# The second and third bf16 pieces of the next batch's queries and keys are made by GpSimd in the 2nd and 3rd attention

## The chip, the cores and the metric

The kernel runs on one core of one Trainium2 chip. The metric is the time of one execution on the device in microseconds (us), lower is better. The engines are TensorE (PE; its weight loads are listed as PEld), VectorE (DVE), ScalarE (ACT), GpSimd (POOL) and SyncE (SP), which here only issues DMAs. Each runs its own instruction stream in order; semaphores hold them together.

## The reference

Four layers run over a tensor of 4 batches of 512 tokens with 128 channels, each on the layer-normed input and with a residual sum:

```python
x = x + _L0_attn_ref(_layernorm(x), w_kv_down, w_kv_up, w_q, w_out)  # 16 heads of 64, causal
x = x + _L0_ffn_ref(_layernorm(x), ...)   # 16 heads of 8 with rotary positions, then 8 experts, top 2
x = x + _L1_attn_ref(_layernorm(x), Wq, Wk, Wv, Wo, bo)              # 16 heads of 8, causal
x = x + _L1_ffn_ref(_layernorm(x), w_gate, w_up, w_down)             # gated SiLU
```

The change touches the second attention (inside `_L0_ffn_ref`) and the third (`_L1_attn_ref`). Both compute softmax(q k^T / sqrt(8)) v per head, with a causal mask. In the second, queries and keys are first rotated: q = t * cos + turned(t) * sin.

## The kernel before, in words

**Exact products in bf16.** To multiply float32 queries and keys in bf16 matmuls, each is split into three bf16 pieces: the first is the value rounded to bf16, the second is the rest rounded, the third is the rest of the rest. The pieces of one batch (128 channels x 512 tokens, in the tile `piece`, index w = 0 for queries and 1 for keys) are spilled by SyncE to memory (`q_pieces`, 3 DMAs; `k_pieces`, 5 DMAs) and read back stacked (`QS`, `KS`): 72 rows per head, so that one matmul holds all products of pieces. SyncE's `spill` waits for `split` of the queries, issues 3, waits for `split` of the keys, issues 5, waits until all have landed, and `spill_and_stack` then restacks the four groups of four heads, each once the scores of that group are done (6 DMAs a group).

**Batches and steps.** The second attention consists of the stages B0 (operands of the first batch, beside the last batch of the first attention), B1 (a list of three stages, one per batch with a next batch) and B2 (the last batch). The third is C0, C1, C2 in the same way. One batch goes through 43 steps. There are 40 score tiles of 128x512, in 4 groups of 10; the causal layout packs blocks of 512, 384+128 and 256+256 columns. At step n the engines do:

- TensorE: the scores of tile n (L923), then the scores of a tile 15 further on for the row maxima (`max_scores`, L898 and L900; from step 25 on these are of the next batch and need its stacked keys), then what belongs to the next batch (transposes, the products `q`, `qr`, `k`, `kr`, L889), then the values (L963) of tiles 0 to 3, 4 to 7 and 8 to 9 of a group, each 3 steps after its last tile. These wait for `causal`, the count of selects done.
- ScalarE: the exponential of tile n into the ring `PS` (L1421).
- GpSimd: the affine select that zeroes the masked part of tile n (`only_earlier`, L801). At steps 0 and 2 it also makes the inverse root for the layer norm.
- VectorE: the row maxima of the tile 15 ahead (L1680, L1676), which frees one of the four `work` banks for TensorE; at steps 5, 15, 25 and 35 the maxima of a group are split into bf16 pieces (L1693 to L1696), turned by TensorE (L909) and copied into `QS` (L1704), which the scores of that group need; and the operands of the next batch.

The order within each engine is written out by hand, step by step; `step(...)` increments a semaphore and makes VectorE wait for its own instruction.

**The operands of the next batch on VectorE.** In the second attention `operand(s, b, step, w, k)` runs at steps 9 + 4w + k: k = 0 multiplies by cos and sin (L1891, L1893, out of PSUM), k = 1 adds the two into `qk`, which is the tile `H` (L1883), and makes the first piece (L1853), k = 2 makes the other two (`other_pieces`: L1856 subtracts, L1857 casts, L1858 subtracts). In the third attention `plain(s, b, step, w, k)` runs at steps 8 + 4w + k: k = 0 copies the product out of PSUM into `qk` (L2166) and makes the first piece, k = 1 the others. Queries and keys use the same `qk`, one after the other, and VectorE keeps the rest in `rot`.

## Time and profile before

| | |
|---|---|
| median of 3 runs | 1206.19 us (1205.05 to 1207.98) |
| the profiled execution | 1203.65 us |
| its span | 1201.9 us |
| instructions | 20143 |
| mean granted TensorE clock | 0.893 of full speed |
| second attention, batches with a next batch | three, from 543, 602 and 659 us |
| third attention, batches with a next batch | three, from 958, 1010 and 1062 us |

The span is the time from the first to the last instruction in the profile. A profile's time of an instruction runs from its start to its end as recorded; matmuls are pipelined, so their times overlap. "Idle before" is the engine's idle time ahead of an instruction and in angle brackets what ended it.

### The profile page before, as it was taken

To read this page: it belongs to the slowest core of one execution; us is meant where nothing else is said; L and a number is where in the kernel's file an instruction comes from. 1 tells how busy PE (TensorE), PEld (TensorE's weight loads), DVE (VectorE), ACT (ScalarE), POOL (GpSimd) and SP (SyncE) were. 2 spreads that over 40 slices of the span, in tenths; PEclk is the share of its full clock that TensorE was granted. 3 is DMA by queue.
4 is the path that set the end of the run, shared out by engine and by line. 5 is a ranking of instruction groups with operands and counts; after the bars stand their busy time and mean duration, and the time that the engine had idled before them with its cause. 6 is when DMAs were issued, how large, how long until landed. Compare 5 with 4: busy or idle time off the path is not lost.

```text
span 1201.9 us, 20143 instructions
## 1 busy us (share of the span) xinstructions
PE 971.8 (81%) x6268; PEld 642.4 (53%) x6300; DVE 892.8 (74%) x2282; ACT 585.6 (49%) x1036; POOL 529.9 (44%) x904
## 2 busy tenths in 40 slices
PE   5799989998999898867878788545942488898887
PEld 3377767776777676643434445224941245354434
DVE  3879978997799779968898988841214588898933
ACT  3367746774777465703545354513610145454642
POOL 2078728872887288902232332117226123232320
PEclk9799999999999999968898987666975589999999
DMA  5000000000000000560303130004314221313100
GB/s 143 1 1 2 1 1 1 0 0 1 0 0 0 18 1 14 116 164 14 100 15 102 28 105 28 0 10 49 66 44 115 52 74 41 89 40 88 35 9 26
DMA packets 60662, 47.97 MB, mean 40 GB/s; under 512 B 14332, under 2 KB 56992, under 8 KB 60576
## 3 DMA queue, kind: packets, MB, share of 16 engines
q1 hardware_dynamic: 57888, 42.40, 13.2%
q0 software_dynamic: 2688, 4.54, 2.5%
q8 instruction: 40, 0.66, 0.2%
q14 instruction: 46, 0.38, 0.1%
HBM read 33.70 MB, written 12.58 MB: 39 GB/s over the span
## 4 chain that ended last, share of the span: by engine, by line
PE 49%; DVE 33%; issue 10%; POOL 3%; ACT 2%; DMA 1%; another core or an unknown queue 0%; DVEq 0%; ACTq 0%; POOLq 0%
PE scores L927 8%; DVE MX L1680 8%; PE work L889 7%; PE values L949 7%; PE work L898 6%; PE values L963 4%; PE scores L923 3%; PE work L1074 3%; DVE sums L1727 3%; PE values L1273 2%; POOL G L836 2%; DVE QS L1704 2%; PE scores L928 2%; DVE MX L1676 2%; DVE yT L1723 2%
## 5 line engine op out<-in xcount | busy, mean ns | idle before, releaser
L1421 ACT ACTIVATE PS<-scores 128x512 f32<-128x512 f32 x320 | 187.1, 598 | 188.2 <-PE scores L923 185.5
L801 POOL TENSOR_SCALAR_AFFINE_SELECT PS<-PS 128x256 f32<-128x256 f32 (+1 forms) x320 | 121.5, 383 | 329.2 <-ACT PS L1421 327.1
L793 POOL TENSOR_TENSOR PL<-full,PH 128x512 fp32r<-128x512 f32 x160 | 205.7, 1286 | 29.9 <-POOL full L781 29.5
L1680 DVE TENSOR_REDUCE MX<-work 128x1 f32<-128x512 f32 (+2 forms) x384 | 177.0, 504 | 35.9 <-PE work L900 34.9
L898 PE MATMUL work<-KS,QS 72*128 72x512 bf16 (+3 forms) x512 | 151.8, 338 | 57.7 <-DVE MX L1680 24.5
L1396 ACT ACTIVATE full<-scores 128x512 f32<-128x512 f32 x160 | 95.5, 597 | 123.6 <-PE scores L928 67.3
L923 PE MATMUL scores<-QS,KS 108*128 108x384 bf16 (+3 forms) x512 | 134.7, 328 | 20.8 <-DVE QS L1704 15.7
L1672 DVE CUSTOM_DVE_ANT_0 work<-work,causal 128x128 f32<-128x128 f32 (+3 forms) x256 | 119.3, 502 | 28.2 <-PE work L898 26.3
L781 POOL TENSOR_SCALAR_AFFINE_SELECT PH<-PH 128x256 fp32r<-128x256 f32 (+1 forms) x160 | 60.7, 380 | 141.8 <-ACT PH L1397 141.1
L1727 DVE RECIPROCAL sums<-sums 128x128 f32<-128x128 f32 x128 | 120.5, 941 | 0.0
L898 PEld LDWEIGHTS work<-KS,QS 72*128 72x128 bf16 x512 | 54.1, 106 | 100.6 <-DVE MX L1680 30.9
L900 PE MATMUL work<-causal,identb 128*128 128x128 bf16 x512 | 107.5, 240 | 0.0
L927 PE MATMUL scores<-QH,latH 128*128 128x128 f32 (+3 forms) x256 | 95.5, 373 | 8.4 <-DVE VL L1809 6.4
L963 PE MATMUL values<-PS,VS 128*32 128x512 f32 (+3 forms) x1024 | 99.1, 491 | 0.2
L949 PE MATMUL values<-PH,VH 128*128 128x128 f32 (+3 forms) x256 | 93.1, 425 | 2.0 <-ACT yT L1413 1.8
L1397 ACT ACTIVATE PH<-scores 128x512 fp32r<-128x512 f32 x160 | 94.7, 592 | 0.0
L923 PEld LDWEIGHTS scores<-QS,KS 108*128 108x128 bf16 x512 | 43.6, 103 | 84.0 <-ACT PS L1421 36.1
L927 PE MATMUL scores<-QL,latH 128*128 128x128 f32 (+3 forms) x256 | 83.6, 327 | 0.0
L927 PE MATMUL scores<-QH,latL 128*128 128x128 f32 (+3 forms) x256 | 83.1, 325 | 0.0
L1723 DVE TENSOR_TENSOR yT<-yT,sums 128x128 f32<-128x128 f32 x128 | 76.8, 600 | 1.7
L949 PE MATMUL values<-PL,VH 128*128 128x128 f32 (+3 forms) x256 | 67.1, 323 | 3.0 <-POOL PL L793 2.9
L928 PE MATMUL scores<-MT,selb 128*128 128x384 bf16 (+3 forms) x224 | 67.5, 301 | 0.0
(208 smaller groups left out, 2045.2 us busy)
## 6 DMA issues: line engine op xcount, KB each, us to landing
QS<-q_pieces SPq DMA_DIRECT2D x96, 96.0 KB
KS<-k_pieces SPq DMA_DIRECT2D x96, 96.0 KB
k_pieces<-piece SPq DMA_DIRECT2D x40, 128.0 KB, 2.4
q_pieces<-piece SPq DMA_DIRECT2D x24, 128.0 KB, 2.4
W<-in_w SPq DMA_DIRECT2D x1, 2048.0 KB, 8.4
exp_out<-sums SPq DMA_DIRECT2D x8, 256.0 KB, 2.3
rows_home<-yT SPq DMA_DIRECT2D x4, 256.0 KB, 2.3
out<-X SPq DMA_DIRECT2D x4, 256.0 KB, 2.3
```

The lines of the kernel that those rows point to most:

```text
L793: nc.gpsimd.tensor_tensor(PL[:, n % P_RING, :], full[:, n % FULL_RING, :], PH[:, n % P_RING, :].bitcast(F32), ALU.subtract).then_inc(s.low ...
L801: nc.gpsimd.affine_select(blocks, blocks, [[0, blocks.shape[1]], [1, P]], ALU.is_ge, nought, base=0, channel_multiplier=-1).then_inc(s.cau ...
L898: last = pe.matmul(bank[:, c:c + w], q(h, i * P, (i + 1) * P), k(h, 0, w), start=True, stop=added)
L900: last = pe.matmul(bank[:, c + w - P:c + w], identb[:, :], causal[:, T - P:T], start=False, stop=True)
L923: last = pe.matmul(bank[:, c:c + w], passes[0][1](h, q0, q0 + P), passes[0][0](h, q0, q0 + w), start=True, stop=True)
L927: pe.matmul(bank[:, c:c + w], key(h, q0, q0 + P), q(h, q0, q0 + w), start=k == 0, stop=False)
L949: last = pe.matmul(pv[use % PV_BANKS][0:block.shape[1], T - w:T], block, part[:, n % P_RING, c:c + w], start=first, stop=final, skip_group ...
L963: last = pe.matmul(pv[g % PV_BANKS][row:row + COLS, T - w:T], VS[:, j, h, :], PS[:, slot, c:c + w], start=j == 0, stop=j == 2, skip_group_ ...
L1421: nc.scalar.activation(PS[:, n % PS_RING, :], st[n % ST_BANKS][:, :], ACT.Exp, scale=HD_S ** -0.5).then_inc(s.probs.sem, 1)
L1672: last = v.tensor_tensor_reduce(src[:, c:c + w], src[:, c:c + w], causal[:, T - w:T], 1.0, -3e38, ALU.add, ALU.max, MX[:, g % 2, i, h % GR ...
L1680: last = v.tensor_reduce(MX[:, g % 2, i, h % GROUP:h % GROUP + 1], src[:, c:c + w], AX_X, ALU.max, negate=True)
L1727: v.reciprocal(sums[:, p % 2, tokens], sums[:, p % 2, tokens]).then_inc(s.inverse.sem, 1)
```

## The change

`other_pieces` is moved to GpSimd for the three stages B1 and the three stages C1, for queries and keys. B0 and C0 keep the old code. GpSimd runs the new `other_pieces(s, w)` right after its select of step 8 + 4w + `lead`, with `lead` 2 in the second attention and 0 in the third. VectorE signals its first piece with the new semaphore `lead`, and before it writes `qk` for the keys it waits (`operand_taken`) until GpSimd has taken the queries. GpSimd keeps the rest in `sums`, which these stages don't use. The third piece increments `split`, on which SyncE's spill waits, as before.

```diff
+                self.lead, self.piece = tallies.get("lead"), tallies.get("piece")
...
-                    more = dict(step=steps + 3 * GROUPS + last_steps * (b > 0), pieces=GROUPS)
+                    more = dict(step=steps - 6 + 3 * GROUPS + last_steps * (b > 0), pieces=GROUPS, lead=2, piece=4)
...
+            def other_pieces(s, w):
+
+                pool.wait_ge(s.lead.sem, s.lead.at(0, w + 1))
+                rest = sums[:, w, :]
+                nc.gpsimd.tensor_tensor(rest, qk, piece[:, w, 0, :], ALU.subtract).then_inc(s.piece.sem, 1)
+                pool.wait_ge(s.piece.sem, s.piece.at(0, 2 * w + 1))
+                nc.gpsimd.tensor_copy(piece[:, w, 1, :], rest).then_inc(s.piece.sem, 1)
+                pool.wait_ge(s.piece.sem, s.piece.at(0, 2 * w + 2))
+                nc.gpsimd.tensor_tensor(piece[:, w, 2, :], rest, piece[:, w, 1, :], ALU.subtract).then_inc(s.split.sem, 1)
+
-            def stage(phases, norms, following, last_norms, last_norm_step, beside=None):
+            def stage(phases, norms, following, last_norms, last_norm_step, beside=None, lead=0):
                 _, loop, last = phases
                 if last.low is None:
                     for s in loop:
-                        attention(s, 0, s, norms, NORM_STEP)
+                        def pieces(n):
+                            for w in range(2):
+                                if n == OPERAND_STEP + 4 * w + lead:
+                                    other_pieces(s, w)
+
+                        attention(s, 0, s, norms, NORM_STEP, pieces)
...
-            stage((B0, B1, B2), 2, M0, 0, NORM_STEP, first_routing)
+            stage((B0, B1, B2), 2, M0, 0, NORM_STEP, first_routing, lead=2)
...
+            def leading_piece(s, w):
+
+                v.tensor_copy(piece[:, w, 0, :], qk).then_inc(s.lead.sem, 1)
+
+            def operand_taken(s, w):
+
+                if w > 0:
+                    dve.wait_ge(s.piece.sem, s.piece.at(0, 2 * w - 1))
+
...
-            def operand(s, b, step, w, k):
+            def operand(s, b, step, w, k, on_gpsimd):
...
+                    if on_gpsimd:
+                        operand_taken(s, w)
                     step(v.tensor_tensor(qk, rot[:, 0, :], rot[:, 1, :], ALU.add))
-                    first_piece(step, w)
-                if k == 2:
+                    if on_gpsimd:
+                        leading_piece(s, w)
+                    else:
+                        first_piece(step, w)
+                if k == 2 and not on_gpsimd:
                     other_pieces(s, b, step, w)
...
-            def plain(s, b, step, w, k):
+            def plain(s, b, step, w, k, on_gpsimd):
...
                     s.work.wait_ready(dve, b, name)
+                    if on_gpsimd:
+                        operand_taken(s, w)
                     v.tensor_copy(qk, bank(s, name)[:, :]).then_inc(free(s, name), 1)
                     s.work.wait_copied(dve, b, name)
-                    first_piece(step, w)
-                else:
+                    if on_gpsimd:
+                        leading_piece(s, w)
+                    else:
+                        first_piece(step, w)
+                elif not on_gpsimd:
                     other_pieces(s, b, step, w)
```

## Rows read from the trace of the kernel before

**Rows 1.** The page's totals: busy us (share of the span) xinstructions of each engine.

```profile
PE 971.8 (81%) x6268; PEld 642.4 (53%) x6300; DVE 892.8 (74%) x2282; ACT 585.6 (49%) x1036; POOL 529.9 (44%) x904
```

**Rows 2.** Instructions of `piece` on VectorE: ns min/median/max, first and last start.

```profile
L1856 DVE TENSOR_TENSOR rot<-H,piece x16: 680/682/898, 474.3 to 1082.0; 128x512 f32<-128x512 f32 x16
L1857 DVE CAST piece<-rot x16: 426/428/562, 475.1 to 1082.7; 128x512 bf16<-128x512 f32 x16
L1858 DVE TENSOR_TENSOR piece<-rot,piece x16: 691/693/1701, 475.6 to 1083.3; 128x512 bf16<-128x512 f32 x16
```

**Rows 3.** Windows: us, busy PE, PEld, DVE, ACT, POOL, granted clock, DMA share, GB/s.

```profile
556.00:574.00 18.00, 13.92 (x104) 6.83 (x103) 17.33 (x36) 7.22 (x13) 5.37 (x12) 0.97 0.09 25
574.00:580.50 6.50, 6.50 (x37) 2.90 (x37) 4.14 (x8) 1.88 (x4) 0.99 (x3) 0.51 0.58 159
1024.00:1038.00 14.00, 10.10 (x83) 4.56 (x75) 13.46 (x31) 5.82 (x10) 4.04 (x10) 0.99 0.28 76
```

**Rows 4.** Timeline of TensorE, second attention: start us, us, engine, line [idle before].

```profile
564.09 0.22 PE L900 MATMUL work<-causal,identb 128*128 128x128 bf16 x1
...
568.33 0.64 PE L963 MATMUL values<-PS,VS 128*32 128x512 f32 x4
...
573.91 0.40 PE L898 MATMUL work<-KS,QS 72*128 72x256 bf16 x1 [2.66 <-DVE yT L1743]
```

**Rows 5.** The chain of waits, same batch: start us, us, what.

```profile
571.88 0.70 DVE piece L1858
```

**Rows 6.** Timeline of VectorE, same batch of the second attention.

```profile
561.89 0.43 DVE L1853 CAST piece<-H 128x512 bf16<-128x512 f32 x1
...
563.03 0.68 DVE L1856 TENSOR_TENSOR rot<-H,piece 128x512 f32<-128x512 f32 x1
...
565.54 0.68 DVE L1676 TENSOR_REDUCE MX<-work 128x2 f32<-128x512 f32 x1
...
568.71 0.43 DVE L1853 CAST piece<-H 128x512 bf16<-128x512 f32 x1
...
569.78 0.16 DVE L1693 TENSOR_SCALAR MS<-MX 128x16 bf16<-128x16 f32 x1
...
570.49 0.90 DVE L1856 TENSOR_TENSOR rot<-H,piece 128x512 f32<-128x512 f32 x1
```

**Rows 7.** SyncE and TensorE in that batch; then TensorE's waits on KS.

```profile
572.60 3.10 SPq L656 DMA_DIRECT2D k_pieces<-piece  x5
...
582.75 0.39 PE L898 MATMUL work<-KS,QS 72*128 72x512 bf16 x1
...
  DMA KS<-k_pieces: 0.3, 1
```

**Rows 8.** Timelines of the third attention's second batch: GpSimd, VectorE, TensorE, SyncE.

```profile
1021.91 0.41 POOL L801 TENSOR_SCALAR_AFFINE_SELECT PS<-PS 128x256 f32<-128x256 f32 x1 [0.31 <-ACT PS L1421]
...
1024.17 0.43 DVE L1853 CAST piece<-H 128x512 bf16<-128x512 f32 x1
...
1026.54 0.64 PE L963 MATMUL values<-PS,VS 128*32 128x256 f32 x8
...
1044.13 0.38 PE L898 MATMUL work<-KS,QS 72*128 72x512 bf16 x1
...
1032.89 3.10 SPq L656 DMA_DIRECT2D k_pieces<-piece  x5
```

**Rows 9.** GpSimd by line: count, busy us, mean ns, idle before.

```profile
L793 POOL TENSOR_TENSOR PL<-full,PH 128x512 fp32r<-128x512 f32 x160 | 205.7, 1286 | 29.9 <-POOL full L781 29.5
...
L801 POOL TENSOR_SCALAR_AFFINE_SELECT PS<-PS 128x256 f32<-128x256 f32 x192 | 82.1, 429 | 155.1 <-ACT PS L1421 153.3
L801 POOL TENSOR_SCALAR_AFFINE_SELECT PS<-PS 128x128 f32<-128x128 f32 x128 | 39.5, 312 | 174.0 <-ACT PS L1421 173.7
```

**Rows 10.** VectorE by line, 60 to 500 us (first two), 540 to 718 us (last).

```profile
L1693 DVE TENSOR_SCALAR MS<-MX 128x16 bf16<-128x16 f32 x15 | 8.2, 543 | 0.0
L1883 DVE TENSOR_TENSOR H<-rot 128x512 f32<-128x512 f32 x2 | 3.3, 1634 | 0.0
...
L1883 DVE TENSOR_TENSOR H<-rot 128x512 f32<-128x512 f32 x6 | 4.1, 679 | 0.0
```

More of the change, by code:

```diff
@@ L565, in small_phases @@
             stacks = {f"stack{g}": (16 * STACK_READS, 0) for g in range(GROUPS)}
-            stage = Stage.first(tag, work, norms=norms, step=(steps + 3, 0), pieces=(1, 0), split=(2, 0), spilt=(spills, 0),
+            stage = Stage.first(tag, work, norms=norms, step=(steps + 3, 0), pieces=(1, 0), lead=(0, 0), piece=(0, 0), split=(2, 0), spilt=(spills, 0),
                                 **{k: (0, starts.get(k, 0)) for k in core}, **stacks)
@@ L573, in small_phases @@
                 if b < B - 1:
-                    more = dict(step=steps + 3 * GROUPS + last_steps * (b > 0), pieces=GROUPS)
+                    more = dict(step=steps - 6 + 3 * GROUPS + last_steps * (b > 0), pieces=GROUPS, lead=2, piece=4)
                     work = small_names(own, small_following(products), ["v"])
                 else:
-                    more = dict(step=3 * (GROUPS - 1) + 2 * last_steps, pieces=GROUPS - 1, var=0, rstd=0, normed=0, split=0,
+                    more = dict(step=3 * (GROUPS - 1) + 2 * last_steps, pieces=GROUPS - 1, lead=0, piece=0, var=0, rstd=0, normed=0, split=0,
                                 spilt=0, **{f"stack{g}": 0 for g in range(GROUPS)})
@@ L1905, in before_second @@
                         if n == SECOND_OPERAND_STEP + 4 * w + 1 + k:
-                            operand(B0, 0, b_step, w, k)
+                            operand(B0, 0, b_step, w, k, False)
             attention(A2, 0, step, 1, before_second, None)
@@ L1944, in following @@
                             if n == OPERAND_STEP + 4 * w + 1 + k:
-                                operand(s, 0, step, w, k)
+                                operand(s, 0, step, w, k, True)
                 attention(s, 0, step, GROUP, own, following)
@@ L2175, in _ @@
             for w in range(2):
-                plain(C0, 0, c_step, w, 0)
-                plain(C0, 0, c_step, w, 1)
+                plain(C0, 0, c_step, w, 0, False)
+                plain(C0, 0, c_step, w, 1, False)
             for b in range(1, B):
@@ L2194, in following @@
                             if n == OPERAND_STEP + 4 * w + k:
-                                plain(s, 0, step, w, k)
+                                plain(s, 0, step, w, k, True)
                 attention(s, 0, step, GROUP, own, following)
```

## Prediction

> **What bounds the kernel now.** I read the engine totals first: TensorE is busy for 81% of the span, VectorE for 74%, GpSimd for 44% [rows 1]. An average says nothing of the stretches that the change touches, so next came the rows of the instructions that move: each of the three VectorE lines ran 16 times, from 474.3 to 1083.3 us [rows 2]. The first batch of each small attention keeps the old code (4 of the 16); six batches, with queries and keys each, make 12 runs of three instructions that move.
>
> Then the windows of one batch of either attention. In 556 to 574 us VectorE is busy 17.33 of 18 us and TensorE 13.92; in 1024 to 1038 us it is 13.46 of 14 against 10.10 [rows 3]. So VectorE is the bound where the pieces are made. Behind it, in 574 to 580.5, TensorE is busy all of the time at a mean granted clock of 0.51, nearly the lower of its two levels (1.2 against 2.4 GHz), right after it stood idle for 2.66 us [rows 3, 4]. In the chain of waits the keys' third piece ends at 572.58, with no slack before it [rows 5].
>
> Last I followed what comes after the pieces. SyncE issues the five spills of the keys' pieces at 572.60, then the restacking; TensorE's first product for the next batch (128x512, at 582.75) waited 0.3 us for the stacked keys [rows 7]. From the third piece to that product are 10.2 us of transfers. **This transfer path stands just behind VectorE as a second bound.** In the third attention it starts at 1032.89 and is through at about 1043.1; TensorE gets to its product at 1044.13 [rows 8], 1.0 us later.
>
> **What goes from VectorE.** The three instructions take 0.68 + 0.43 + 0.69 = 1.80 us at their medians [rows 2], some 1.87 with the gaps between them; the keys' run, whose first took 0.90, goes from 570.49 to 572.57, 2.08 us [rows 5, 6]. A batch loses 3.95 us of VectorE, six batches 23.7 us. VectorE's one new wait, before the keys overwrite the shared buffer, is for GpSimd's first subtraction of the queries, done some 1.5 us after their first piece (561.89); the keys' first piece starts at 568.71 [rows 6], and even 1.9 us sooner this is long past: no cost.
>
> **What comes to GpSimd.** The subtractions have 128x512 elements; the nearest row is the subtraction of the first attention, 1286 ns [rows 9]. There is no GpSimd cast in the trace. From below, the affine select grows from 0.31 to 0.43 us from 128 to 256 elements, which makes 0.66 at 512; from above stands the two-input 1.29 [rows 9]. I take 0.66, since a cast walks one input like the select. The wait for the own instruction before costs 29.5/160 = 0.18 us, twice. One run is 1.29 + 0.66 + 1.29 + 0.36 = 3.6 us (to 4.2 with the slow cast), against 1.9 to 2.1 on VectorE: 43 us over 12 runs, on an engine that has the room. The question is where it stands in the queue.
>
> **The keys in the second attention.** VectorE's removed queries' run would put the keys' first piece 1.87 us earlier, but TensorE is not that early: the maximum that VectorE reduces at 565.54 was ready only at 564.3 [rows 4, 6]. That leaves about 1.1 us: the piece is done at 568.0 instead of 569.14. GpSimd is through with the queries' run (562.3 + 3.6 = 565.9) and its three late selects by 567, so it starts at once and ends at 571.7, against 572.57. **The key spill starts 0.9 us earlier, and the next batch's first product with it**; with a cast of 1.29 it is 0.3 us. I take 0.9 us for each of the three batches: whatever VectorE gains more than this waits there. The late selects done by 567 are in time for the values that started at 568.33 [rows 4].
>
> **Where both meet.** A VectorE instruction with two SBUF inputs, or a scale or cast from SBUF to SBUF, is longer beside a GpSimd subtraction: the rotation's sum took 1634 ns in the first attention against 679 in the second, the same shape; the tiny scale that opens the split of the maxima 543 against 160; one third piece 1701 against 693 [rows 2, 6, 10]. The new keys' run on GpSimd (568.0 to 571.7) lies on exactly the four tiny split instructions that start at 569.78 now [rows 6]. From below they lose 0.4 us (the scale's excess), from above the rest of one subtraction, the cast and one more subtraction, 0.7 + 0.66 + 1.3 = 2.7. I take 1.5, the middle, as no row shows them in this place. Of the 3.95 us, 1.1 can't be had (TensorE late) and 1.5 go here: 1.4 is left, still more than the 0.9 that the transfers allow; at 2.7 it would be 0.2.
>
> The Trainium skill, SBUF — State Buffer, section "SBUF: two separate sides", says that VectorE and GpSimd take turns at one pair of ports, and that whichever starts first keeps it for its whole instruction. The trace agrees: 1634 is 679 and most of a 1286.
>
> **The queue in the third attention.** GpSimd takes the queries' run after select 8, done at 1022.32, and first waits for VectorE's piece, done at 1024.60: 2.3 us in which select 9 would have been made. The run ends at 1028.2; VectorE's next cast may slip in, so select 9 is done at 1028.7 to 1029.1. TensorE's values of tiles 8 and 9 start at 1026.54 now [rows 8]. **TensorE stands still for 2.2 to 2.6 us**, in its order, with the next maxima behind it, and VectorE runs out of them: the 1.9 us that it saved on the queries are gone. The keys' run then goes from about 1030.1 to 1033.7 and holds select 13 and its values in the same way; the key spill starts at 1033.7 against 1032.89, which uses 0.8 of the 1.0 us of slack. Of the keys' 2.0 us on VectorE up to 1.0 may be left at the next batch's first product; at worst it is 1.0 lost. I take 0.1 us for each of the three batches. (In the second attention the run stands after select 10, and VectorE's piece comes 1.5 us after it, not 2.3.)
>
> **The sum.** 3 x 0.9 + 3 x 0.1 = 3.0 us. The profiled execution took 1203.65 us (its span of 1201.9 and 1.75 around it) and becomes 1200.65. The median of the runs shown lies 2.54 us above the profiled one: 1203.2 us.
>
> **Rivals.**
> 1. *The freed time comes through.* If the split is hardly stopped and the transfers take less than 10.2 us once TensorE is earlier, a batch gains up to 3.95. For: VectorE is busy 96% of its window [rows 3]. Against: TensorE's 0.3 us wait for the stacked keys is already there. The whole is 23.7 us, 1182.5; half, likelier within this case, 1194. Chance 0.15.
> 2. *GpSimd's queue makes it slower.* TensorE's new idle time in the third attention is as long as the 2.66 us after which its clock stood at 0.51 for 6.5 us [rows 3, 4]. If it falls here too, the next four steps (3.5 us of TensorE work) take up to 3 us more, and half of that is won back where a later low stretch goes: 1.5 us lost in each batch of the third attention. It decides once select 9 is done later than 1028.5. With nothing won in the second attention the time is 1206.2 + 4.5 = 1210.7; the slow cast (0.6 us in six batches) makes it 1214. Chance 0.22.
> 3. *Nothing to be seen.* The keys' third piece is no earlier than VectorE's was (a slower cast, or GpSimd stopped by VectorE), and the third attention comes out even: 1206. Chance 0.25.
> The forecast itself has 0.38.
>
> **How the numbers follow.** The forecast's own range is 1200 to 1206. Faster means here by over 0.2% (2.4 us), about what a measurement can tell. Two thirds of the forecast lie beyond that, one third within. Faster is 0.25 + 0.15 = 0.40; the same 0.13 + 0.23 = 0.36; slower 0.22 + 0.02 = 0.24. The range takes the likelier half of rival 1 and most of rival 2: 1195 to 1211.
>
> **What would show it.** Right: 12 runs on GpSimd of 3.4 to 4.2 us; in the second attention a key spill up to 1 us earlier and a wait of TensorE for the stacked keys of about 1 us in each batch; in the third, TensorE waiting over 2 us for select 9 in each batch; VectorE's split instructions above 0.16 us beside the new runs. Wrong: no such wait in the third attention (then up to 2 us more per batch are won there), a key spill later than now in the second (then nothing is won there), or no wait for the stacked keys (then the cap on the gain is not the transfers).

## The result, and the profile after

The changed kernel took 1192.71 us (median of 4 executions, 1189.70 to 1196.05), the kernel before, on the same chip, 1207.09 (4, 1205.05 to 1209.71). The ratio is 0.988, with a 95% interval of 0.9845 to 0.9916. **It is 14 us faster**; the prediction was 3 us, and 1192.71 lies below the range of 1195 to 1211. The profiled execution took 1189.70 us, its span is 1188.0 against 1201.9: the same 14 us, so the two traces may be laid beside each other.

First the totals of the changed kernel, as in [rows 1], then its chain of waits by engine:

```profile
PE 958.2 (81%) x6300; PEld 642.1 (54%) x6300; DVE 874.5 (74%) x2246; ACT 583.9 (49%) x1036; POOL 559.0 (47%) x940
...
PE 50%; DVE 26%; issue 10%; POOL 6%; DMA 4%; ACT 2%; SPq 2%; DVEq 0%; POOLq 0%; ACTq 0%
```

The kernel before had this chain:

```profile
PE 49%; DVE 33%; issue 10%; POOL 3%; ACT 2%; DMA 1%; another core or an unknown queue 0%; DVEq 0%; ACTq 0%; POOLq 0%
```

VectorE lost 18.3 us of work and 7% of the chain; GpSimd gained 29.1 us and 3% of it, and DMA and SyncE's queue 5%. What left VectorE's part of the chain is now waited for at GpSimd and at transfers.

The moved instructions, which answer to [rows 2] (ns min/median/max, first and last start):

```profile
L1873 DVE CAST piece<-H x12: 427/427/637, 562.4 to 1065.5; 128x512 bf16<-128x512 f32 x12
L821 POOL TENSOR_TENSOR sums<-H,piece x12: 1150/1153/1158, 562.9 to 1066.7; 128x512 f32<-128x512 f32 x12
L823 POOL CAST piece<-sums x12: 609/609/650, 564.1 to 1067.9; 128x512 bf16<-128x512 f32 x12
L825 POOL TENSOR_TENSOR piece<-sums,piece x12: 1152/1157/1176, 564.8 to 1068.6; 128x512 bf16<-128x512 f32 x12
```

All 12 runs are there, and each step of them is cheaper than I took it: 1.15 us a subtraction (not 1.29), 0.61 the cast (not 0.66).

**Where the 14 us are.** I mark the start of each batch by ScalarE's copy of the values' input into `VS`, which both kernels make once per batch. The windows between these marks, first the kernel before (us, busy PE, PEld, DVE, ACT, POOL, granted clock, DMA share, GB/s): the three batches of the second attention that prepare a next one, the three of the third, their sum, and what follows.

```profile
538.99:715.59 176.60, 146.41 (x1164) 77.17 (x1164) 152.39 (x389) 80.62 (x140) 52.23 (x126) 0.90 0.21 57
...
956.87:1009.25 52.38, 47.29 (x365) 23.91 (x364) 44.19 (x107) 27.77 (x48) 15.83 (x41) 0.85 0.23 62
1009.25:1061.63 52.38, 45.20 (x381) 24.22 (x380) 45.93 (x111) 26.89 (x47) 15.85 (x41) 0.93 0.26 66
1061.63:1112.80 51.17, 44.00 (x381) 23.29 (x380) 45.78 (x111) 26.58 (x47) 15.94 (x41) 0.97 0.24 65
956.87:1112.80 155.93, 136.49 (x1125) 71.42 (x1124) 135.89 (x329) 81.23 (x141) 47.61 (x123) 0.92 0.24 65
...
1112.80:1201.90 89.10, 71.86 (x488) 39.90 (x486) 49.41 (x141) 39.57 (x66) 18.91 (x44) 1.00 0.08 23
```

The changed kernel:

```profile
539.36:709.24 169.88, 144.23 (x1165) 77.90 (x1165) 142.36 (x371) 80.34 (x140) 65.83 (x144) 0.91 0.22 59
...
950.92:998.73 47.81, 40.44 (x365) 21.66 (x364) 41.10 (x101) 27.24 (x48) 20.90 (x47) 0.98 0.25 68
998.73:1048.37 49.64, 42.67 (x381) 24.53 (x380) 42.83 (x105) 26.51 (x48) 20.99 (x47) 0.97 0.26 70
1048.37:1097.45 49.08, 41.39 (x381) 23.25 (x380) 42.73 (x105) 26.38 (x48) 21.40 (x47) 1.00 0.26 68
950.92:1097.45 146.53, 124.50 (x1125) 69.44 (x1124) 126.65 (x311) 80.13 (x142) 63.28 (x141) 0.98 0.26 69
...
1097.45:1188.00 90.55, 73.29 (x488) 41.06 (x486) 49.43 (x141) 39.55 (x66) 18.50 (x44) 0.98 0.08 23
```

The second attention gives 6.7 us, the third 9.4. The start is 0.4 later, the stretch of the experts between them 0.4 longer (241.68 against 241.28), and the last stretch 1.45 longer: -6.7 - 9.4 + 0.4 + 0.4 + 1.4 = -13.9, the difference of the spans. The prediction had -2.7 and -0.3. One number in these rows was not in its sum at all: the granted clock of the third attention rose from 0.92 to 0.98.

**The clock, batch by batch.** The trace keeps a record of the granted clock; it is either full (2.4 GHz) or half (1.2 GHz). I cut it at the same marks. A cell is the batch's length and, in brackets, the part of it at the half clock, in us. "Before, again" is a stage with the old code in a kernel that changes only the other attention (`e1_second_only`, `e2_third_only`); "after, again" is the changed kernel once more (`e11_after_again`).

| | 2nd att., 1 | 2 | 3 | 3rd att., 1 | 2 | 3 |
|---|---|---|---|---|---|---|
| before | 61.07 (13.7) | 58.32 (10.2) | 57.21 (10.2) | 52.38 (16.1) | 52.38 (6.8) | 51.17 (3.4) |
| before, again | 61.31 (13.7) | 58.66 (10.2) | 57.52 (10.2) | 51.00 (8.1) | 52.53 (6.8) | 51.23 (3.4) |
| after | 59.31 (10.2) | 55.69 (10.2) | 54.88 (10.2) | 47.81 (2.0) | 49.64 (3.4) | 49.08 (0.0) |
| after, again | 59.86 (10.2) | 55.47 (10.2) | 54.97 (10.2) | 47.74 (1.9) | 49.73 (3.4) | 49.15 (0.0) |
| change in that attention only | 60.11 (10.2) | 55.68 (10.2) | 54.98 (10.2) | 49.56 (4.5) | 48.39 (0.0) | 50.40 (3.4) |

Cells of one code and one batch give the price of the half clock. Batch 2 of the third attention is 48.39 without it and 49.64 with 3.4 us of it, batch 3 is 49.08 without and 50.40 with 3.4: **0.37 to 0.39 us lost per us**. Batch 1 has a dearer pair: 47.81 and 49.56 reach the queries' first piece at the same 12.25 us after the mark, and then only the second has 3.4 us of half clock: 0.51 per us. What lies at the entry of batch 1, where the half clock of the experts' stretch runs on, costs less: 52.38 against 51.00 for 8.0 us, 0.17 per us. In the second attention the same price can't be carried over: see `e12_spill_again`, where it costs nothing.

The third attention has 26.3 us of half clock before and 5.4 after. Of the 20.9 less, 7.2 are at the entry (1.2 us) and 13.7 inside the batches (5.1 to 5.3 us; by the dearest pair, 0.51, it is 7.0). **So 6.3 to 8.2 of its 9.4 us are the clock, and 1.2 to 3.1, or 0.4 to 1.0 a batch, the freed time.** This is an estimate, and it rests on one or two traced executions of each code. The second attention has 3.4 us less, all in batch 1, worth 0 to 1.5. In its batches 2 and 3, with the same 10.2 us before and after, the gains are 2.63 and 2.33, clean of it in amount.

The end explains itself in the same way. The last stretch holds the same code in all kernels: 89.10 us before with hardly any half clock (0.3 us, at its very end), 90.55 after with 3.4 (1103.1 to 1106.6). The Trainium skill, TensorE: Matmul & The Clock Gate, under "Terms", puts the penalty at the throttled time times one half. The rows here give 0.37 to 0.45 in most places, 0.51 in one batch, 0.17 at an entry and nothing in one batch, so mostly less; TensorE also waits for others in that time, but no run here shows that this is the reason.

**The steps, batch 3 of each attention,** where both kernels reach the first piece of the queries at the same time after the mark (from the timelines of VectorE, SyncE and TensorE, us after the mark; `e4_early_spill` comes below):

| | queries' piece | keys' piece | key spill | first product with stacked keys | batch ends |
|---|---|---|---|---|---|
| 2nd, before | 18.60 | 25.45 | 29.34 | 39.71 | 57.21 |
| 2nd, after | 18.61 | 23.99 | 27.65 | 37.79 | 54.88 |
| 3rd, before | 13.53 | 19.28 | 22.38 | 33.66 | 51.17 |
| 3rd, after | 13.52 | 17.10 | 21.45 | 32.00 | 49.08 |
| 3rd, `e4_early_spill` | 13.52 | 17.10 | 17.77 (first piece) | 30.17 | 47.68 |

The third attention's row of before holds 3.4 us of half clock at 1089.0 us, behind the spill, so its product and end are about 1.3 us late by that alone. Now the timeline of the changed kernel, second attention's first batch (start us, us, engine, line, idle before), against [rows 6] and [rows 7]:

```profile
562.88 1.16 POOL L821 TENSOR_TENSOR sums<-H,piece 128x512 f32<-128x512 f32 x1 [1.65 <-DVE piece L1873]
564.10 0.61 POOL L823 CAST piece<-sums 128x512 bf16<-128x512 f32 x1
564.79 1.16 POOL L825 TENSOR_TENSOR piece<-sums,piece 128x512 bf16<-128x512 f32 x1
...
568.54 1.15 POOL L821 TENSOR_TENSOR sums<-H,piece 128x512 f32<-128x512 f32 x1 [1.48 <-DVE piece L1873]
568.97 0.75 DVE L1709 TENSOR_SCALAR MS<-MX 128x16 bf16<-128x16 f32 x1
569.96 0.47 DVE L1711 CAST MS<-MR 128x16 bf16<-128x16 f32 x1
571.69 3.12 SPq L657 DMA_DIRECT2D k_pieces<-piece  x5
581.59 0.39 PE L914 MATMUL work<-KS,QS 72*128 72x512 bf16 x1 [1.49 <-DMA KS<-k_pieces]
```

A run takes 562.88 to 565.95, 3.07 us: the steps follow each other within 0.06 to 0.08 us, where I had put 0.18 twice. From the spill to the first product are 9.9 us, and TensorE waits 1.49 for it: the transfer path is the bound there. In the second and third batch of that attention it waits 0.49 and 0.52. The tiny scale that took 0.16 us in [rows 6] takes 0.75, as it starts inside the subtraction and ends at 569.72, just behind that one's end at 569.69. The Trainium skill, SBUF — State Buffer, section "SBUF: two separate sides", has VectorE wait for the whole of a GpSimd instruction that has the shared ports; the trace agrees.

The third attention's second batch, against [rows 8]:

```profile
1013.66 0.43 DVE L1873 CAST piece<-H 128x512 bf16<-128x512 f32 x1
1014.17 1.15 POOL L821 TENSOR_TENSOR sums<-H,piece 128x512 f32<-128x512 f32 x1 [2.37 <-DVE piece L1873]
1017.18 1.34 POOL L802 TENSOR_SCALAR_AFFINE_SELECT PS<-PS 128x256 f32<-128x256 f32 x4
1017.65 0.64 PE L979 MATMUL values<-PS,VS 128*32 128x256 f32 x8 [1.55 <-POOL PS L802]
1021.87 1.07 PE L979 MATMUL values<-PS,VS 128*32 128x512 f32 x8 [0.85 <-POOL PS L802]
1031.28 0.39 PE L914 MATMUL work<-KS,QS 72*128 72x512 bf16 x1 [0.82 <-DMA KS<-k_pieces]
```

TensorE waits for select 9, then for select 13, then for the keys, each of which is new. The waits of the third attention as a whole (us in total, times, longest) say that it is so in every batch:

```profile
PE values L979 <- POOL PS L802: 6.9, 6, 1.6
...
PE work L914 <- DMA KS<-k_pieces: 4.2, 3, 1.7
```

### The profile page after: what moved, and what is told of

It reads as the page before. It is cut to its first block, busy times and chain, and to the rows that moved or that the text cites. A ratio compares the mean times of both kernels' runs of the same rounds, so it can differ in the third digit from the quotient of the medians.

```text
span 1188.0 us, 20154 instructions
## 1 busy us (share of the span) xinstructions
PE 958.2 (81%) x6300; PEld 642.1 (54%) x6300; DVE 874.5 (74%) x2246; ACT 583.9 (49%) x1036; POOL 559.0 (47%) x940
## 4 chain that ended last, share of the span: by engine, by line
PE 50%; DVE 26%; issue 10%; POOL 6%; DMA 4%; ACT 2%; SPq 2%; DVEq 0%; POOLq 0%; ACTq 0%
PE scores L943 8%; PE work L905 8%; PE values L965 7%; DVE MX L1696 5%; PE work L914 5%; PE values L979 4%; PE work L1090 3%; DVE sums L1743 3%; PE scores L944 3%; PE scores L939 3%; POOL G L852 2%; PE values L1289 2%; DVE yT L1739 2%; DVE QS L1720 2%; DMA KS<-k_pieces 2%
## 5 line engine op out<-in xcount | busy, mean ns | idle before, releaser
L802 POOL TENSOR_SCALAR_AFFINE_SELECT PS<-PS 128x256 f32<-128x256 f32 (+1 forms) x320 | 115.9, 370 | 267.5 <-ACT PS L1437 265.7
L914 PE MATMUL work<-KS,QS 72*128 72x512 bf16 (+3 forms) x512 | 146.3, 327 | 48.6 <-DMA KS<-k_pieces 24.5
L939 PE MATMUL scores<-QS,KS 108*128 108x384 bf16 (+3 forms) x512 | 131.4, 321 | 22.8 <-DVE QS L1720 17.9
L1688 DVE CUSTOM_DVE_ANT_0 work<-work,causal 128x128 f32<-128x128 f32 (+3 forms) x256 | 119.4, 502 | 29.3 <-PE work L914 27.3
L916 PE MATMUL work<-causal,identb 128*128 128x128 bf16 x512 | 104.2, 235 | 0.0
L979 PE MATMUL values<-PS,VS 128*32 128x512 f32 (+3 forms) x1024 | 95.5, 475 | 7.1 <-POOL PS L802 7.0
L944 PE MATMUL scores<-MT,selb 128*128 128x128 bf16 (+3 forms) x256 | 80.3, 314 | 0.0
```

Source lines behind the costliest of these rows:

```text
L802: nc.gpsimd.affine_select(blocks, blocks, [[0, blocks.shape[1]], [1, P]], ALU.is_ge, nought, base=0, channel_multiplier=-1).then_inc(s.cau ...
L914: last = pe.matmul(bank[:, c:c + w], q(h, i * P, (i + 1) * P), k(h, 0, w), start=True, stop=added)
L939: last = pe.matmul(bank[:, c:c + w], passes[0][1](h, q0, q0 + P), passes[0][0](h, q0, q0 + w), start=True, stop=True)
L944: last = pe.matmul(bank[:, c:c + w], selb[:, h % GROUP, :], MT[:, g % 2, q0:q0 + w], start=False, stop=True)
L979: last = pe.matmul(pv[g % PV_BANKS][row:row + COLS, T - w:T], VS[:, j, h, :], PS[:, slot, c:c + w], start=j == 0, stop=j == 2, skip_group_ ...
L1688: last = v.tensor_tensor_reduce(src[:, c:c + w], src[:, c:c + w], causal[:, T - w:T], 1.0, -3e38, ALU.add, ALU.max, MX[:, g % 2, i, h % GR ...
```

## The experiments

In each diff the lines of the changed kernel (for `e9_before_filler` the kernel before) come first. Every kernel was timed in 3 rounds beside the kernel before; the medians of the latter lie between 1207.3 and 1208.1. Single executions differ by more than these medians: those of the kernel before go from 1198.99 to 1216.23 us, and the traced ones of `e1_second_only` (1196.18) and `e3_third_lead1` (1188.97) are the lowest of their ten. So each total is read from medians, and each trace only batch by batch.

**Which attention gives what.** `e1_second_only` and `e2_third_only` make the change in one attention. The lines are those of the first; the other has `"c"` and turns the second attention's calls off.

```diff
+                    moved = tag == "b"
...
-            stage((C0, C1, C2), 1, F0, 1, NORM_STEP)
+            stage((C0, C1, C2), 1, F0, 1, NORM_STEP, moved=False)
...
-                                plain(s, 0, step, w, k, True)
+                                plain(s, 0, step, w, k, False)
```

> The change in the second attention alone. Caps theory (the transfers of the keys end a batch's gain in the second attention; in the third the gain is VectorE's freed time less TensorE's stalls for the held selects, plus a stretch at the low clock level that goes): the three batches lose 1.8 + 2.6 + 2.3 = 6.7 us as in the changed kernel, ratio about 0.9945. Rival (the two attentions gain the same, what is freed on VectorE is what is won): half of the change, about 7 us as well. The two part in the next run and in the waits: the first wants a wait for the stacked keys of 1 us or more in each batch of the second attention.

> The change in the third attention alone. Caps theory: 4.6 + 2.7 + 2.1 = 9.4 us in its three batches, less some 1 us given back behind them, ratio about 0.993, and the low clock stretches at the end of the pieces (6.8, 3.4 and 3.4 us before) gone. Rival: 7 us, 0.994, the clock as before. My prediction had 0.3 us for this part.

Measured: 1202.85 us, ratio 0.9958 (0.9926 to 0.9989), for the second alone; 1199.92, ratio 0.9946 (0.9907 to 0.9984), for the third alone. The two gains, 4.5 and 7.4 us, add up to 11.8, and the intervals hold the 14.4 of the whole. Both attentions gain; that the third would come out even (0.3 us in all) is refuted. Their windows are rows two and five of the table above.

**Is the stall for select 9 the price in the third attention?** `e3_third_lead1` puts GpSimd's run behind select 9.

```diff
-            stage((C0, C1, C2), 1, F0, 1, NORM_STEP)
+            stage((C0, C1, C2), 1, F0, 1, NORM_STEP, lead=1)
```

> The changed kernel, but in the third attention GpSimd makes the pieces one step later, behind selects 9 and 13, on which TensorE's values wait. Caps theory: both stalls of TensorE (1.55 and 0.85 us in a batch) go, but the keys' transfers start no sooner, and TensorE already waits 0.8 us for them: 0 to 1.5 us won in all, about 1192, the wait for the stacked keys up by 1 us or more in each batch. Rival (TensorE's stalls for the selects are on the path all the way): 2.4 us in each of three batches, 7 us, about 1185.

Measured: 1194.02 us, ratio 0.9888 (0.9846 to 0.993), the same as the changed kernel. TensorE's wait for the selects is gone, and this is what its waits of the third attention have in its place (us in total, times, longest):

```profile
PE work L914 <- DMA KS<-k_pieces: 5.4, 3, 2.4
```

The wait for the selects was 6.9 us, and the wait for the keys grew by 1.2, less than the 1 us per batch that was expected. Batch 3, with no half clock in either kernel, takes 48.68 us against 49.08, and its first product with stacked keys is as much earlier (31.59 against 32.00 after the mark). So the two stalls of that batch, 2.1 us, cost 0.4: they were real, and most of them stood in front of the transfers.

**Are the transfers the bound?** `e4_early_spill` lets SyncE spill each piece as soon as it is made, rather than all three behind the last.

```diff
+            def early_spill(s, b):
...
+                for w, home in enumerate((q_pieces, k_pieces)):
+                    at = [(s.lead, w + 1), (s.piece, 2 * w + 2), (s.split, w + 1)]
+                    for k, (tally, n) in enumerate(at):
+                        sp.wait_ge(tally.sem, tally.at(b, n))
+                        for place in range(k, home.shape[1], PIECES):
+                            sp.dma_start(home[:, place], piece[:, w, k, :]).then_inc(s.spilt.sem, 16)
...
+                sp.wait_ge(s.spilt.sem, s.spilt.at(b, s.spilt.per))
...
-                spill(s, b)
+                early_spill(s, b)
```

> The changed kernel, but SyncE spills each piece as soon as it is made (the first and its copy, the second and its copy, the third), in both attentions where GpSimd makes them; after the third piece of the keys one DMA is issued, not five, 2.5 us less. Caps theory: TensorE's wait for the stacked keys (1.5 us in a batch of the second attention, 0.8 in one of the third) goes: 4 to 7 us less than the changed kernel, 1186 to 1189. Rival (VectorE is the bound after the pieces too): the wait goes, the time stays within 1 us of 1193.

Measured: 1184.88 us (1183.08 to 1186.90), ratio 0.9798 (0.9732 to 0.9864), 7.8 below the changed kernel. No product of the next batch waits for its keys any more. Its windows of the third attention:

```profile
951.02:997.41 46.39, 40.31 (x365) 21.53 (x364) 41.27 (x101) 27.27 (x48) 20.90 (x47) 0.98 0.26 70
997.41:1045.08 47.67, 41.20 (x381) 23.16 (x380) 42.91 (x105) 26.41 (x47) 21.39 (x47) 1.00 0.28 73
1045.08:1092.76 47.68, 41.41 (x381) 23.19 (x380) 42.92 (x105) 26.42 (x47) 21.41 (x47) 1.00 0.28 72
```

Batch 3, at the full clock in both, goes from 49.08 to 47.68. In the table of steps, the first product comes 1.83 us earlier and the end 1.40: 0.4 us of the wait for the keys was made up behind it anyway (in the changed kernel too, from product to end 17.08 us against 17.51 of before). The transfers are shown to be a bound. Not all of the 7.8 us is theirs: the two attentions also hold 10.7 us less of half clock (and the stretch between them 7.3 more; it is 2.7 longer). The selects' stalls, 6.5 us in all, are still there.

**Both together.** `e5_lead1_and_spill` has the edits of `e3_third_lead1` and `e4_early_spill`.

> Both of the last two edits: GpSimd's pieces behind selects 9 and 13 in the third attention, and each piece spilled as soon as it is made. Caps theory: with the transfers out of the way the stalls for the selects come to count in the third attention, up to 2.4 us in each of three batches on top of the early spill: 1180 to 1186. Rival: no more than the early spill alone.

Measured: 1186.59 us, ratio 0.9821 (0.9774 to 0.9868): not better than the early spill alone, which the expectation missed. Its windows of the third attention:

```profile
950.28:995.59 45.31, 40.33 (x365) 21.35 (x364) 41.30 (x101) 27.30 (x48) 20.86 (x47) 0.99 0.27 72
995.59:1046.61 51.02, 45.87 (x381) 25.64 (x380) 43.24 (x105) 26.71 (x48) 20.97 (x47) 0.90 0.26 68
1046.61:1096.07 49.46, 44.70 (x381) 25.28 (x380) 43.16 (x105) 26.68 (x48) 20.97 (x47) 0.93 0.25 68
```

Batch 1 gains the 1.1 us that the stalls were worth (45.31 against 46.39, hardly any half clock in either). Batches 2 and 3 have 10.2 and 6.8 us of half clock against none, and are 3.35 and 1.78 longer. What the later run wins was lost to the clock in this execution. That the later run on GpSimd brings the half clock is not shown: the early spill alone, traced again (`e12_spill_again`), has 6.8 and 3.4 us of it there too.

**What the pieces still cost on GpSimd.** In `e6_no_pieces` nobody makes pieces 2 and 3, so its output lacks them; the first piece releases the spill, and the queries' first piece lets VectorE overwrite `qk`.

```diff
-                                if n == OPERAND_STEP + 4 * w + lead:
+                                if False:
...
-                v.tensor_copy(piece[:, w, 0, :], qk).then_inc(s.lead.sem, 1)
+                v.tensor_copy(piece[:, w, 0, :], qk).then_inc(s.split.sem, 1)
...
-                    dve.wait_ge(s.piece.sem, s.piece.at(0, 2 * w - 1))
+                    dve.wait_ge(s.split.sem, s.split.at(0, w))
```

> The second and third pieces of the six moved batches are not made by anyone (left out; the first piece signals the spill): VectorE is relieved as in the changed kernel, GpSimd carries nothing, the keys' transfers start 3 us sooner. Caps theory: all that stood in the way is gone, so 12 to 25 us less than before beyond the 14 of the change is the most that any placing of the pieces can give; I expect 1178 to 1184. Rival (the change already gives all of VectorE's freed time): within 2 us of 1193.

Measured: 1176.32 us, ratio 0.9733 (0.9686 to 0.978), a little below what was expected. The pieces cost 16.4 us on GpSimd. Batch 3 of the third attention, without half clock, takes 45.87: 3.2 less than in the changed kernel, and 1.8 less than with the early spill. So 1.4 of the 3.2 are the transfers' start, about 1.1 the stalls (`e5_lead1_and_spill`), and the rest, some 0.7, is not taken apart further; the shared ports are the candidate.

**Is it VectorE's freed time at all?** `e7_twice` keeps GpSimd's pieces and has VectorE do two subtractions and a cast of the same sizes besides, into tiles that nobody reads.

```diff
+            def once_more(step, w):
...
+                step(v.tensor_tensor(rot[:, 0, :], qk, MT[:, 0, :], ALU.subtract))
+                step(v.tensor_copy(MT[:, 1, :], rot[:, 0, :]))
+                step(v.tensor_tensor(MT[:, 0, :], rot[:, 0, :], MT[:, 1, :], ALU.subtract))
...
+                if k == 2 and on_gpsimd:
+                    once_more(step, w)
```

> The changed kernel, but VectorE still does two subtractions and a cast of the same shapes, in the same places, into tiles that nobody reads (an extra, the output is not touched). This is the price of GpSimd's new runs without the relief. Caps theory: VectorE keeps its 3.95 us a batch and is stopped by GpSimd on top, 1 to 2 us a batch in both attentions, while the keys' transfers start 1 us sooner or not at all: 1207 to 1219. Rival (the two engines hardly stop each other): 1204 to 1208.

Measured: 1221.48 us, ratio 1.0103 (1.0052 to 1.0154), above what was expected. Its windows of the two attentions:

```profile
538.58:724.82 186.24, 151.31 (x1171) 80.62 (x1171) 161.98 (x389) 80.71 (x141) 71.76 (x144) 0.87 0.21 55
...
969.57:1129.29 159.72, 134.44 (x1125) 73.20 (x1124) 144.70 (x329) 80.50 (x142) 68.06 (x141) 0.91 0.23 63
```

The instructions put back, in the two attentions (count, busy us, mean ns, idle before):

```profile
L1875 DVE TENSOR_TENSOR MT<-rot,MT 128x512 bf16<-128x512 f32 x12 | 16.0, 1335 | 0.4
L1873 DVE TENSOR_TENSOR rot<-H,MT 128x512 f32<-128x512 f32 x12 | 16.0, 1333 | 0.0
L1874 DVE CAST MT<-rot 128x512 bf16<-128x512 f32 x12 | 8.0, 665 | 0.4
```

They take 40.0 us. The same shapes took 22.8 in these six batches of the kernel before (their medians of 682, 428 and 693 ns are in [rows 2]): beside GpSimd's runs each is half as long again or twice as long. So this is not the freed time alone put back, but that time and what the two engines cost each other.

The two attentions are 16.4 and 13.2 us longer than in the changed kernel, 29.6 in all. They hold 40.1 us more of half clock (17.1 and 23.0), worth up to 17 at 0.42 and 20 at 0.51. At least 9 us are thus the load itself. Together with `e6_no_pieces`, where neither engine has it and 31.4 us go from the kernel before, this shows that the change lives on VectorE's time.

**The place in the queue in the second attention.** `e8_second_lead0` puts GpSimd's run two selects earlier there.

```diff
-            stage((B0, B1, B2), 2, M0, 0, NORM_STEP, first_routing, lead=2)
+            stage((B0, B1, B2), 2, M0, 0, NORM_STEP, first_routing, lead=0)
```

> The changed kernel, but in the second attention GpSimd waits for VectorE's piece two steps sooner, behind selects 8 and 12, as it does in the third. VectorE's pieces come no sooner, so selects 9 and 13 are held: TensorE stalls for them by some 3 to 5 us in a batch for select 9 (the rotation makes the piece late), which is more than the 1.5 us that it waits for the transfers anyway. Caps theory: 1 to 3 us lost in each batch, 1196 to 1202. Rival (the place of the run in GpSimd's queue is of no account): 1193.

Measured: 1208.21 us, ratio 0.9992 (0.9962 to 1.0022): the whole gain is gone, which was not expected. TensorE's waits in its second attention (us in total, times, longest):

```profile
PE values L979 <- POOL PS L802: 19.5, 6, 3.9
```

The batches take 64.43, 61.45 and 59.90 us. The last has the same 10.2 us of half clock as the changed kernel's and is 5.0 longer, so the queue does this without more of the half clock: GpSimd waits for VectorE's first piece 31.4 us in 6 times, up to 6.4, with the next selects behind it (in the changed kernel 1.65 and 1.48 in its first batch), and the keys' piece comes 28.31 us after the mark, not 23.99. A queue that makes it slower, as in rival 2, exists; it decides where the run stands too early, not in this change.

**Can work in TensorE's gaps hold its clock?** `e9_before_filler` is the kernel before, with two matmuls into a free bank at each of steps 13 to 19 of the third attention.

```diff
+                        if wo is CWo and following is not None and 13 <= n < 20:
+                            filler(n, 2)
...
+                            pe.matmul(pv[1 if n < 16 else 0][:, :], identb[:, :], causal[:, :], start=True, stop=True,
+                                      skip_group_check=True)
```

> The kernel before, with two extra 128x512 bf16 matmuls of TensorE (0.22 us each at the higher clock level) in each of steps 13 to 19 of the third attention's three batches, written to an output bank that is free there; nothing reads them. TensorE idles 3.9 us in these steps now, waiting for VectorE. Clock theory (the idle time before is what drops the clock, and a low stretch costs 0.42 us per us, as the batches of the runs so far give): the low stretches of 6.8, 3.4 and 3.4 us behind these steps go, worth up to 5.7 us, less up to 1 us a batch for the fillers: 1202 to 1206 against 1207, low time in the third attention below 7 us. Rival (the clock follows something else, or the third attention is bound by VectorE and the clock there costs nothing): 0 to 3 us slower.

Measured: 1205.86 us, ratio 0.9964 (0.9936 to 0.9991). Batch 1 is 48.67 with 1.3 us of half clock, against 52.38 with 16.1 and 51.00 with 8.1. Batch 2 keeps its 6.8 us and batch 3 its 3.4, and these are 1.4 and 0.2 longer (53.80, 51.39). Filling the gaps does not settle it there: inconclusive.

**The best version.** `e10_spill_filler` is the early spill with such matmuls in the second attention: 14 (first batch) or 3 (others) ahead of the transpose at step 6, one at each of steps 14 to 17.

```diff
+                        if wo is BWo and following is not None and (n == SMALL_TURN_STEP or 14 <= n < 18):
+                            filler(n, (14 if is_first else 3) if n == SMALL_TURN_STEP else 1)
```

> The early spill, with extra matmuls of the same kind in the second attention: before the transpose of step 6, where TensorE idles for the layer norm (14 in the first batch, 3 in the others), and one in each of steps 14 to 17. Clock theory: the 24 us at the low level in the second attention (6.8, then 3.4 five times) shrink to under 12, worth 3 to 5 us, less 1 to 2 for the fillers: 1181 to 1184. Rival: 1185 to 1188, as the fillers stand in the way of TensorE's own work.

Measured: 1178.45 us (1175.94 to 1180.90), ratio 0.9759 (0.9705 to 0.9814), better than expected, below every execution of the early spill in both of its measurements, and better than both kernels. Second attention, first of `e4_early_spill`, then of this kernel:

```profile
539.32:706.67 167.35, 141.22 (x1163) 74.97 (x1162) 143.13 (x371) 80.22 (x141) 65.43 (x144) 0.93 0.22 60
```

```profile
542.32:701.32 159.00, 139.27 (x1186) 76.31 (x1191) 142.32 (x371) 80.37 (x140) 65.80 (x144) 0.99 0.23 64
```

The half clock falls from 23.9 to 3.4 us and the stretch by 8.35, 0.41 per us, with more matmuls in it. The third attention is 141.74 in both; the last stretch loses 2.8 with 6.8 us of half clock. The mark at which the second begins is 3.0 later. It has 6.8 us more half clock ahead of it (58.0 against 51.2), but `e3_third_lead1`, with 54.6, has its mark 0.3 earlier than `e4_early_spill`: the reason stays open.

**How much is luck?** `e11_after_again` is the changed kernel again, `e12_spill_again` the early spill again.

> The changed kernel again, unaltered, beside the others on the same chip: 1191 to 1196, and how much of 14 us is the execution's own clock.

> The early spill again, unaltered, on the same chip as the changed kernel: 1183 to 1187, 7 to 10 us below the changed kernel (caps theory), or less than 4 below it, if the first measurement owed to the clock of its executions.

Measured: 1192.8 us, ratio 0.9876 (0.9809 to 0.9943), where one of the four executions took 3121.74 us, for which nothing here gives a reason (it hardly moves the median, and the ratio leaves it out); and 1184.15, ratio 0.9793 (0.9741 to 0.9846). Both times repeat. The changed kernel's table row does too, to 0.6 us in each batch. The early spill's does not: its batches 2 and 3 of the third attention are 50.73 (6.8) and 49.09 (3.4) here, against 47.67 and 47.68 without half clock, 0.45 and 0.41 per us. In the second attention its batch 2 has 10.2 us of half clock against 6.8 and takes 54.93 against 55.06: there it costs nothing. And the last stretch, the same code in all:

```profile
1096.82:1188.80 91.98, 74.76 (x488) 42.04 (x486) 49.69 (x141) 39.76 (x66) 18.58 (x44) 0.96 0.08 23
```

With `e4_early_spill` it took 89.14 and has half clock only in its last 0.6 us; with 6.8 us it is 2.84 longer, 0.42 per us. That is the 1.45 us given back behind the third attention of the changed kernel, for its 3.4 us.

## Why the prediction was wrong

The direction was right, the size was not: 3.0 us against 14. Step by step:

- **What bounds the kernel** was read rightly. VectorE's time was the bound where the pieces are made (`e6_no_pieces`, `e7_twice`), and the transfers stood just behind it (0.49 to 1.67 us of wait in the six batches; `e4_early_spill`). Of the signs named, the wait for the keys came, at half of its size in two batches of the second attention; the wait for select 9 came with 1.55 us instead of over 2.
- **The run on GpSimd** was mis-sized: 3.6 us (range 3.4 to 4.2), measured 3.07. The subtraction was taken from one whose operands are both of four bytes (1286 ns), the gap from the first attention (0.18, measured 0.06 to 0.08).
- **The second attention's term**, 0.9 us a batch, measured 2.3 to 2.6 in batches 2 and 3. The key spill comes 1.69 us earlier in batch 3: the keys' piece 1.46 (I had 1.1, with TensorE as the limit), the rest by the shorter run. Another 0.2 us came in the transfers (10.37 to 10.14) and 0.4 behind the product. The cap was the right mechanism with the wrong height.
- **The split of the maxima** was to lose 1.5 us a batch. By the rows L1709 grew from 257 to 357 ns on average and L1711 from 233 to 292 (over 12 of each in the second attention). In the one place where a run lies on it that is 0.75 for 0.16 and 0.47 for 0.17: about 0.9 us. Off by 0.6, within its bounds. VectorE's busy time fell by 18.3 us, not by the 23.7 that moved; such stops are where the rest is.
- **The third attention's term**, 0.1 us a batch, is one of the two steps that failed. Select 9 is done 3.95 us after the first piece starts, not 4.5 to 4.9, and TensorE waits 1.55 us, not 2.2 to 2.6. "The 1.9 us saved on the queries are gone" is false: the keys' piece comes 2.18 us earlier in batch 3, all of the 1.9 that VectorE saved on the queries and a little more. The key spill comes 0.93 us *earlier*, not 0.8 later. The stall held TensorE up, VectorE by much less, and it stood in front of the transfers. The estimate without the clock is 0.4 to 1.0 us a batch.
- **The clock** is the other step that failed, and the larger one. It stood in the prediction as a risk (rival 2: 1.5 us lost per batch), and the sum has no term for it, without a reason. Stretches of the kind that it named as low, 6.5 us at 0.51 in [rows 3], went with the change in the third attention. This is 6.3 to 8.2 us, half of the result. The price that rival 2 used, up to 3 us for 6.5 us (0.46 per us) before it halved it, was about right; the other sign was not weighed.

In sum: 5.2 to 6.7 us in the second attention where 2.7 were said, 1.2 to 3.1 in the third where 0.3 were, 6 to 10 of clock in both where nothing was, less 1.4 of clock at the end. Without the clock 6 to 10 us are left by this estimate, so the direction was not luck.

**Why does the half clock go in the third attention?** Without the early spill it is down with the change in every trace: inside the batches 17.1 us in both with the old code, 3.4 to 6.8 in five with the new one. The kernel before with fillers has 10.2. With VectorE's load put back (`e7_twice`) it is 27.3, so that load matters. It is not the whole: with the early spill it is 0 in two traces, 10.2 in one and, in `e5_lead1_and_spill`, 17.1. Two windows of 13.84 us from the queries' first piece of batch 3, before and after, fit the reading that TensorE now stands idle less (us, busy PE, PEld, DVE, ACT, POOL, clock, DMA share, GB/s):

```profile
1075.16:1089.00 13.84, 10.28 (x87) 4.69 (x79) 13.36 (x29) 5.79 (x11) 3.65 (x10) 1.00 0.28 77
```

```profile
1061.89:1075.73 13.84, 11.03 (x108) 5.64 (x101) 12.49 (x27) 6.24 (x12) 9.94 (x18) 1.00 0.29 79
```

Right behind the first, at 1089.0, the clock falls; behind the second it doesn't. TensorE did 108 matmuls against 87. That this is the cause is argued, not shown: `e9_before_filler` raised TensorE's activity in just this place and cleared one batch of three. Two executions of one code (`e4_early_spill`, `e12_spill_again`) differ by 10.2 us of it inside the third attention. **Open** stays, then, what decides in which batch it falls.

## What to carry to other kernels

Where an instruction moves off a bounding engine, look for the second bound and move it too: here a spill that waited for the last of three pieces hid 8 us (some of it clock), and 2.1 us of stalls in front of that bound cost 0.4 until it was gone. Price TensorE's low stretches in both directions: read how many us of the kernel before run at the half clock in the stretch that becomes shorter, and put about 0.4 us for each into the range as a gain, not only as a risk. And a helper engine that works in order must get the moved work close to when its input is ready: two selects too early cost the whole gain (`e8_second_lead0`).

## What the hardware showed that I had not expected

- A GpSimd subtraction of 128x512 with one bf16 operand takes 1153 ns, where the one without in [rows 9] takes 1286 ns; a cast to bf16 of that size 609 ns; dependent instructions follow within 0.06 to 0.08 us.
- VectorE's subtractions of 128x512 took 1333 to 1335 ns beside these runs of GpSimd, against medians of 682 and 693 in [rows 2].
- Half clock costs 0.37 to 0.51 us per us inside the third attention, 0.42 in the last stretch, 0.17 at the entry of the third, and nothing in a batch of the second (54.93 with 10.2 us, 55.06 with 6.8).
- A few matmuls into an unused bank, placed where TensorE waits, made 167.35 us into 159.00, but in the kernel before they helped one batch in three.
